# Key norm folded into the row-sum matmul, first key projection quarter moved behind the layer norm

## What was changed

The first key quarter is no longer projected inside the layer norm; it runs after it, like the others. The per-tile key norm (square root on ScalarE, clamp, reciprocal, scaling of the key tile on VectorE) goes; only the sum of squares stays with each tile. In `phase_pa` the two late tiles are rotated first, then one square root, one clamp, one reciprocal and one cast serve all 8 tiles. Each tile's reciprocal norms, in bf16, take the place of the ones column as the stationary operand of the row-sum matmuls.

```diff
--- before.py
+++ after.py
@@ -90,6 +90,7 @@
         self.st1 = e(nc.sbuf_tensor("st1", [128, NT, 32], F32))
         self.st2 = e(nc.sbuf_tensor("st2", [128, NTO, 32], F32))
         self.kst = e(nc.sbuf_tensor("kst", [128, NT, 4], F32))
+        self.rn_bf = e(nc.sbuf_tensor("rn_bf", [128, 8], BF16))
         self.aT = e(nc.sbuf_tensor("aT", [128, ND], F32))
         self.gates = e(nc.sbuf_tensor("gates", [128, NTO, E], F32))
         self.logit = e(nc.sbuf_tensor("logit", [128, NTO, E], F32))
@@ -134,15 +135,8 @@
                 nc.psum_tensor(self._nm("ps_a") + str(i), [1, OCW], F32))
                 for i in range(NQ)]
             for sp_i in (1, 0):
-                wd0 = self._get_wdma(blk, "k", 0)
-                self._proj_bias_stage(blk, "k", 0)
-
-                def after_ln_tile(t, blk=blk, wd0=wd0):
-                    self._proj_qt(blk, "k", 0, t, wd0, first_t=(t == 0))
-                self.phase_ln1(blk, sp_i, after_tile=after_ln_tile)
-                self.free["wbuf0"] = (self.sp, self.sp.n)
-                self.free["bstg0"] = (self.sp, self.sp.n)
-                self.phase_proj(blk, sp_i, "k", start_q=1)
+                self.phase_ln1(blk, sp_i)
+                self.phase_proj(blk, sp_i, "k")
                 tpq = NTO // NQ
 
                 def after_q(q, sp_i=sp_i, blk=blk, tpq=tpq):
@@ -502,7 +496,7 @@
         self.free["tmp8"] = (sv, sv.n)
 
     def _rope_norm_k_tile(self, blk, sp_i, t):
-        sc, sv = self.sc, self.sv
+        sv = self.sv
         g = sp_i * self.NTO + t
         self._rope_tile(blk, self.k_sb, t, g, "k")
 
@@ -516,28 +510,6 @@
                 in1=self.k_sb[:, t, :], op0=ALU.mult, op1=ALU.mult,
                 accum_out=self.kst[:, g, 0:1]))
         self.free["tmp8"] = (sv, sv.n)
-        ssq_done = sv.n
-
-        @blk.scalar
-        def _(s, g=g, ssq_done=ssq_done):
-            s.wait_ge(sv.h, ssq_done)
-            sc.inc(s.activation(out=self.kst[:, g, 1:2],
-                                in_=self.kst[:, g, 0:1], func=AF.Sqrt))
-        nrm_done = sc.n
-
-        @blk.vector
-        def _(v, t=t, g=g, nrm_done=nrm_done):
-            v.wait_ge(sc.h, nrm_done)
-            v.tensor_scalar(out=self.kst[:, g, 2:3],
-                            in0=self.kst[:, g, 1:2],
-                            scalar1=NORM_EPS, scalar2=None, op0=ALU.max)
-            v.drain()
-            v.reciprocal(out=self.kst[:, g, 3:4], in_=self.kst[:, g, 2:3])
-            v.drain()
-            sv.inc(v.tensor_scalar(out=self.k_sb[:, t, :],
-                                   in0=self.k_sb[:, t, :],
-                                   scalar1=self.kst[:, g, 3:4],
-                                   scalar2=None, op0=ALU.mult))
 
     def phase_pa(self, blk, sp_i, ps_a, late=()):
         NTO, NQ, OCW = self.NTO, self.NQ, self.OCW
@@ -546,10 +518,37 @@
         last = sp_i == 0
         late = set(late)
         order = [t for t in range(NTO) if t not in late] + sorted(late)
+        g0 = sp_i * NTO
+        for t in sorted(late):
+            self._rope_norm_k_tile(blk, sp_i, t)
+        ssq = self.kst[:, g0:g0 + NTO, 0:1]
+        nrm = self.kst[:, g0:g0 + NTO, 1:2]
+        clm = self.kst[:, g0:g0 + NTO, 2:3]
+        rnm = self.kst[:, g0:g0 + NTO, 3:4]
+
+        @blk.vector
+        def _(v):
+            v.drain()
+        ssq_all = self.sv.n
+
+        @blk.scalar
+        def _(s, ssq_all=ssq_all):
+            s.wait_ge(sv.h, ssq_all)
+            self.sc.inc(s.activation(out=nrm, in_=ssq, func=AF.Sqrt))
+        nrm_done = self.sc.n
+
+        @blk.vector
+        def _(v, nrm_done=nrm_done):
+            v.wait_ge(self.sc.h, nrm_done)
+            v.tensor_scalar(out=clm, in0=nrm, scalar1=NORM_EPS, scalar2=None,
+                            op0=ALU.max)
+            v.drain()
+            v.reciprocal(out=rnm, in_=clm)
+            v.drain()
+            sv.inc(v.tensor_copy(out=self.rn_bf[:, 0:NTO], in_=rnm))
+        rn_done = sv.n
         for t in order:
             is_late = t in late
-            if is_late:
-                self._rope_norm_k_tile(blk, sp_i, t)
             @blk.vector
             def _(v, t=t, is_late=is_late):
                 if t == order[0] or is_late:
@@ -565,8 +564,9 @@
             @blk.tensor
             def _(te, t=t, p_done=p_done, is_first=is_first, is_last=is_last):
                 te.wait_ge(sv.h, p_done)
+                te.wait_ge(sv.h, rn_done)
                 for qi in range(NQ):
-                    mm = te.matmul(ps_a[qi][:, :], self.ones_c[:, :],
+                    mm = te.matmul(ps_a[qi][:, :], self.rn_bf[:, t:t + 1],
                                    self.v_sb[:, t, qi * OCW:(qi + 1) * OCW],
                                    start=is_first, stop=is_last)
                 if is_last:
```

## The computation

```python
# x is (4, 2048, 2048)
QKV = einsum('bsd,ed->bse', layernorm(x), W_in) + b_in
Q, K, V = split(QKV, 3)
Q, K = rope(Q), rope(K)                  # the first 1024 features are rotated
# feature_map(K) = K / max(sqrt(sum(K*K, -1)), 1e-12)
A = sum(feature_map(K) * V, axis=-2)     # one row of 2048 per sequence
Y = (A[:, None, :] * Q) @ W_out.T + b_out
x = x + Y + layernorm(x)
x = x + moe(layernorm(x))                # 8 experts, top 2, all computed densely
```

## Baseline

| | before |
|---|---|
| time, median of 2 runs | 2180.26 us (2180.11 to 2180.41) |
| the profiled execution: its time / span of its slowest core | 2182.49 us / 2180.7 us |
| cores | 2168.0 to 2180.7 us, granted clock 0.894 to 0.895 |
| busy: PE / VectorE (DVE) / ScalarE (ACT) | 1784.0 (82%) / 652.8 (30%) / 51.3 us (2%) |
| keys, values and row sums of both halves | about 0 to 830 us |
| loads of x (1 MB each, 24 in all) | 6.5 us from issue to landing, median |
| stretch 51.9 to 82.4 us (one pair of tiles in the layer norm) | PE busy 14.53 of 30.50 us, granted clock 0.72 |
| stretch 158 to 188 us (key projection alone) | PE busy 30.00 of 30.00 us, granted clock 1.00 |
| stretch 265 to 290 us (boundary of two value quarters) | PE busy 15.78 of 25.00 us, granted clock 0.80 |
| stretch 395 to 426 us (late tiles and products) | PE busy 10.76, DVE 26.17 of 31.00 us, clock 0.64 |

### Its profile

The page is one execution under the profiler, slowest core; times in us unless marked ns, Lnnn a source line. Parts: engine busy times, 40 slices in busy tenths (PEclk is TensorE's granted clock), DMA queues, the critical chain, the costliest instruction groups (busy, mean ns, idle before and its releaser), DMA issues.

```text
span 2180.7 us, 19999 instructions; the slowest of 8 cores (2168.0 to 2180.7 us)
## 1 busy us (share of the span) xinstructions
PE 1784.0 (82%) x8104; PEld 778.8 (36%) x8104; DVE 652.8 (30%) x1093; ACT 51.3 (2%) x68; POOL 79.6 (4%) x90
## 2 busy tenths in 40 slices
PE   2479968545998768964885299999999999999994
PEld 1234423122443223432333144444444444444441
DVE  2431243543113442134245322222222222222223
ACT  0000010000000000000000200000000000000000
POOL 1000000000000000000000000000000000000000
PEclk9689988767999878976996599999999999999996
DMA  8235454311553542464350225555555555555524
GB/s 155 80 46 64 58 86 93 58 58 49 78 78 49 72 64 33 60 94 144 57 77 1 39 39 78 78 78 78 78 78 78 78 78 78 78 78 78 78 39 154
DMA packets 132122, 158.68 MB, mean 73 GB/s; under 512 B 7097, under 2 KB 127929, under 8 KB 127937
## 3 DMA queue, kind: packets, MB, share of 16 engines
q0 software_dynamic: 118448, 117.54, 38.6%
q1 hardware_dynamic: 13586, 39.87, 5.8%
HBM read 266.53 MB, written 8.40 MB: 126 GB/s over the span
## 4 chain that ended last, share of the span: by engine, by line
PE 47%; DVE 2%; DMA 1%; issue 1%; ACT 1%; DVEq 0%; ACTq 0%; SPq 0%
PE ps_m L912 41%; PE ps_m L697 5%; DMA x_scr<-x_all 1%; PE ps_tr L316 1%; DVE xln_scr L297 0%; ACT L800 0%; PE ps_m L702 0%; DVE x L874 0%; DVE x2T L324 0%; PE ps_l L756 0%; DVE x L658 0%; DVE st L249 0%; ACT L276 0%; PE ps_gt L836 0%; ACT gst L800 0%
## 5 line engine op out<-in xcount | busy, mean ns | idle before, releaser
L912 PE MATMUL ps_m<-wbuf,x2T 128*128 128x512 bf16 x4096 | 886.4, 380 | 0.1
L434 PE MATMUL ps_m<-wbuf,xlnT 128*128 128x512 bf16 x2560 | 624.0, 400 | 85.2 <-DVE v_sb L448 56.0
L912 PEld LDWEIGHTS ps_m<-wbuf,x2T 128*128 128x128 bf16 x4096 | 401.3, 98 | 484.9 <-issue 3.2
L925 DVE SCALAR_TENSOR_TENSOR x<-ps_m,gates,x 128x512 f32<-128x512 f32 x256 | 192.2, 751 | 694.8 <-PE ps_m L912 694.8
L434 PEld LDWEIGHTS ps_m<-wbuf,xlnT 128*128 128x128 bf16 x2560 | 248.0, 102 | 420.4 <-issue 181.4
L316 PE MATMUL ps_tr<-ident_bf,xln_scr 128*128 128x128 bf16 x384 | 42.3, 298 | 147.3 <-DVE xln_scr L297 147.3
L697 PE MATMUL ps_m<-wbuf,qT 128*128 128x512 bf16 x512 | 121.8, 393 | 26.7 <-DMA bstg<-biases 15.4
L448 DVE CAST k_sb<-ps_m 128x512 bf16<-128x512 f32 x64 | 44.3, 692 | 258.1 <-PE ps_m L439 258.1
L448 DVE CAST v_sb<-ps_m 128x512 bf16<-128x512 f32 x64 | 43.7, 690 | 180.4 <-PE ps_m L439 180.4
L316 PEld LDWEIGHTS ps_tr<-ident_bf,xln_scr 128*128 128x128 bf16 x384 | 36.9, 138 | 152.8 <-issue 152.8
L697 PEld LDWEIGHTS ps_m<-wbuf,qT 128*128 128x128 bf16 x512 | 48.9, 100 | 91.1 <-issue 41.7
(11 more groups left out here) (75 smaller groups left out, 401.9 us busy)
## 6 DMA issues: line engine op xcount, KB each, us to landing
wbuf<-e_w POOLq DMA_DIRECT2D x32, 2048.0 KB, 16.5
x_scr<-x_all SPq DMA_DIRECT2D x24, 1024.0 KB, 6.5
wbuf<-w_kT POOLq DMA_DIRECT2D x8, 2048.0 KB, 18.4
wbuf<-w_vT POOLq DMA_DIRECT2D x8, 2048.0 KB, 19.2
wbuf<-w_qT POOLq DMA_DIRECT2D x4, 2048.0 KB, 18.1
wbuf<-w_oT POOLq DMA_DIRECT2D x4, 2048.0 KB, 17.2
y<-x SPq DMA_DIRECT2D x8, 1024.0 KB, 12.4
ct<-cos_t SPq DMA_DIRECT2D x24, 128.0 KB, 6.8
```

Of the source, the lines that this page charges most:

```text
L434: te.matmul(ps[:, :], self.xlnT[:, dc, t * 128:(t + 1) * 128], self.wbuf[q % 2][:, dc, :], start=(dc == 0), stop=False)
L912: mm = te.matmul(ps[:, :], self.x2T[:, dc, t * 128:(t + 1) * 128], self.wbuf[si % 2][:, dc, :], start=(dc == 0), stop=(dc == ND - 1))
L925: sv.inc(v.scalar_tensor_tensor(out=self.x1[:, t, q * OCW:(q + 1) * OCW], in0=ps[:, :], scalar=self.gates[:, t, e_i:e_i + 1], in1=self.x1[ ...
```

## Timing with the edit

Run time went down by 3.8%.

| | before | after |
|---|---|---|
| time, median of all runs | 2181.86 us (10 runs) | 2099.4 us (11 runs) |
| ratio | | 0.9616, 95% interval 0.9605 to 0.9628 |
| profiled execution: time / span of the slowest core | 2182.49 / 2180.7 us | 2096.13 / 2094.3 us |
| granted clock, mean over the span | 0.894 to 0.895 | 0.916 to 0.920 |
| busy: PE / VectorE / ScalarE | 1784.0 / 652.8 / 51.3 us | 1758.8 / 637.2 / 30.5 us |

The ratio leaves out executions in which one die ran at a lower clock, as all comparisons here do. It amounts to about 84 us. PE has the same number of matmuls (8104) and still 25 us less busy time: some of them ran at a higher clock.

The account below looks back on a forecast made before the run. The prediction took PE–VectorE hand-overs in the layer norm and value stage as the bound, not throughput. From 2180 us it took 32 (split), 36 (norm), 6 (late tiles) and 4 (clock): 2102 us, range 2085 to 2124.

Parts of the forecast that it names:

- The prices: Layer norm: a key tile costs the serial chain 7.2 or 6.6 us, against 3.87 us in the dense stretch behind it.
- a hand-over alone: Layer norm and value stage: hand-overs between PE and VectorE bound both, and not either engine's throughput.
- Moving the key quarter: Layer norm: each half removes 55 us and adds 31; after charges 18 us per half, less some 4: -32 us.
- waiting on x loads: Layer norm: 4 us of waits per half, as x loads are reused every 17 us instead of 30.
- x and weight loads would share the queues: Early in the first half: sharing the queues takes some 4 us off the gain.
- The norm at the boundaries between value quarters: Value stage: 3.0 us of VectorE's order saved per tile, two tiles at six boundaries: -36 us.
- The step from rows to pause: Value quarter boundaries: VectorE's 3.0 us per tile, from sum of squares to next rotation, is all on PE's wait.
- The step behind it: Value boundaries: 6.0 us is less than the 9.3 waited, so all comes through; full clock may add some 4 us.
- The late tiles: Late tiles of each half: two norm chains become one per half, -6 us.
- The strongest counter-case: Layer norm: x loads take 12 us, first key quarter runs at half clock; 155 instead of 122 us per half, 2204 us.
- a split: Layer norm: the first key quarter runs behind it instead of inside, -32 us over both halves.
- the hoped-for clock: Behind PE's pauses: shorter pauses may keep PE at full clock, some 4 us more.

## Review

### Why the prediction was right

The forecast was 2102 us; the kernel took 2099.4 us, a ratio of 0.9616 (0.9605 to 0.9628). The main cause has two parts that add up. With only the first key quarter moved behind the layer norm the kernel took 2139.3 us, 42 us less than before; with only the key norm folded into the row sums it took 2143.4 us, 38 us less.

**Where the limit was: right, but half named.** The prediction said that VectorE and PE hand over to each other in the layer norm, so that a key tile costs the chain 7.2 or 6.6 us there and 3.87 us where PE works without pauses. The prices held. It called this a hand-over alone. For the most part it is the clock: after the layer norm's pauses the granted clock was at its 1.2 GHz level (mean 0.67 over that stage of the second half), and a key tile's 16 matmuls took 5.2 to 6.0 us instead of 3.6. With throw-away matmuls as fillers in those pauses and the order kept, the mean was 1.00, 14 of the 16 tiles took 3.6 us and the kernel 2149.4 us. Of these 32 us about 28 come from the key tiles, the rest mostly from transposes that the fillers sped up too. What the order itself costs is 4.87 us per tile against 3.87, about 8 us per half. So of the 42 us that moving the quarter brought, most is the clock of the key tiles and up to 16 us the order, less what the moved quarter pays: slow first key tiles (5.5 us with the quarter alone moved) and waits for x, and with a wait for weights saved (both below). The Trainium skill, "TensorE: Matmul & The Clock Gate", section "Why this matters for your kernels", advises against idle gaps of PE between bursts of matmuls; the trace agrees: the key tile that came behind a gap of 10.8 us and one burst of transposes took 5.79 us, and 3.61 us with the gap filled.

**Moving the key quarter: -32 us forecast, 42 us measured** by itself (44.8 between the markers of the full change). Two terms were off. The prediction charged 4 us per half for waiting on x loads that come every 17 us instead of 30; the second half waited 0.6 us. And for the first half it deducted 4 us more because x and weight loads would share the queues. In the trace they don't: by their bytes x goes through one queue (q1, 8.9 MB until 130 us, of which the eight x loads are 8.4) and the weights through another (q0, 4.3 MB, the two weight loads), and only the DMA engines are shared. The waits for x in that layer norm did come, 5.6 us in the three pairs behind the first, of the 8 us charged. But the kernel before had waited 7.6 us for its weights and bias before the first key tile, and the prediction credited nothing for that wait leaving the chain: with the quarter behind the layer norm PE's first key tile waits for no load.

**The norm at the boundaries between value quarters: -36 us forecast, 30.6 us measured.** The step from rows to pause was right: 3.0 us of VectorE's order per key tile is the round trip to ScalarE (1.68 us of waiting), the clamp, the reciprocal and the scaling, and the six pauses of PE shrank by 35.1 us, from 56.0 to 20.9. The step behind it failed: the prediction added 4 us because shorter pauses might keep PE at full clock. They did not. Behind the pauses of 3.5 us the next tile took 6.15 to 6.56 us; behind those of 9.2 to 9.6 us it had taken about 5.3 us at four boundaries and 6.3 and 6.5 at two. So the six boundaries gave back about 4.5 us. With the pauses filled by 50 throw-away transposes each, the tile took 3.6 us and the kernel 2083.5 us, 14 us less than with the pauses left open. VectorE resumed as late and the weights were being loaded as before, so it was the pause, and neither the PSUM buffers nor the weight load. Why the same pause of 9.2 us was followed by 5.3 us once and by 6.5 another time stays open.

**The late tiles: -6 us forecast, 6.4 us measured** (3.4 and 3.0 us): two chains of norm became one for all eight tiles in each half.

**The strongest counter-case** was x loads of 12 us when bunched and a first key quarter at half clock throughout. In the changed kernel the loads took 6.6 us in the median, and only the first key tile of each half was slow, 4.96 and 4.47 us against 3.63.

The total was met within 3 us because a split taken too small by 10 us stood beside a norm taken too large by 9 us, the hoped-for clock included. That these cancelled was luck; what the prediction had right is that both stages lay on the critical path and that both parts pay.

### What to carry to other kernels

Work interleaved into a stage with pauses runs at that stage's clock: price it by the rows there (5.2 to 6.0 us a tile here) against the rows of a dense stretch (3.6 us), and interleaving loses when its hidden time is smaller than that difference plus the hand-over. Shortening a pause need not bring more than its length: from 9.3 to 3.5 us it brought nothing of the slow tile behind it here, while filling it did; the granted clock behind the pause tells. A scale per row that only feeds a sum over rows can be the stationary operand of the matmul that forms the sum, and then costs no pass over the data.

### What the runs showed of the hardware

- A pause of 3.48 us was followed, from the start of the next tile, by about 5.7 us at a granted clock of 0.50, and one of 9.22 us by about 3.4 us. Nor did one length have one price: two pauses of 9.22 us were followed by tiles of 5.30 and 6.51 us, and with the norm alone folded one boundary of the same kind as its neighbours had the clock back at 1.00 within 3 us, so that its quarter took 35.8 us instead of 37.4. The price of a pause in clock isn't set by its length alone here.
- Both kinds of filler held the clock: matmuls of 512 columns, and transposes of 128 columns. With the latter it read 1.00 through a stretch in which PE did nothing but transposes for 3 us, at each of six boundaries the tile behind took 3.61 or 3.62 us, and without them 6.15 us or more. The Trainium skill, "TensorE: Matmul & The Clock Gate", section "What's actually happening", ties the clock to how busy PE has been; the trace agrees, and shows that work whose result is thrown away counts.
- Each square root of the key norm in the kernel before, 16 in all, came with its own load of ScalarE's table, 1283 ns each, though all 16 ask for the same function. The Trainium skill, "ScalarE: Activation LUTs", section "What ACT_TABLE_LOAD costs", gives about 1283 ns for the load as well, which the trace bears out, and a further drain of about 1380 ns. That the trace doesn't show: VectorE waited 1.68 us in all for load and square root together.
